# An on-chip sort of the edges in place of their ranks and scatters in a graph layer kernel

## The chip, the cores and the metric

The kernel runs on one core of one Trainium2 chip. A core has five engines with their own instruction streams: TensorE (PE; weight loads PEld), VectorE (DVE), ScalarE (ACT), GpSimd (POOL) and SyncE (SP), and 16 DMA engines. The metric is the device time of one execution in microseconds. The time before is 3346.89 us, the median of 3 runs (3345.89 to 3353.51).

## The reference

One layer of a graph network over 6250 rows of 512 float32 and 100000 edges (src is the row that receives, dst the row that is read; the edges come sorted by dst):

```
xn  = layernorm(x)
agg = segment_sum(xn[dst], src)                      # 100000 edges
gnn = relu(xn @ self_w.T + self_b + agg @ neigh_w.T + neigh_b)
h0  = layernorm(xn, g1, be1)
q, k, v = sigmoid(h0 @ Wq + bq), sigmoid(h0 @ Wk + bk), h0 @ Wv + bv
mix = flow_attention(q, k, v) @ Wo + bo              # needs the sums of q and k over all rows
mix = (xn + mix) plus a GELU block of 256 hidden units on its layernorm
x   = x + gnn + mix
x   = x + mixture_of_experts(layernorm(x))           # 8 experts, top 2
```

The result is the last x, 6250 x 512.

## The kernel before

The rows stand in 49 tiles of 128 (the last has 106). Code is written by hand for each engine, with semaphores; a helper `stages` runs the named parts of a tile with an offset in tiles, as a loop of two tiles per turn. The stages follow each other with a barrier between them:

- First stage (0 to 224 us, lines 289 to 643). The 100000 edges lie as 128 partitions x 782 edges, `srcs` and `dsts`. A bucket is a tile of destination rows; each bucket is padded to whole edge tiles of 128, 834 in all. VectorE finds the rank of every edge in its bucket within its partition: for 25 pairs of buckets, `steps_of` (L525), a running sum (L543) and `placed_of` (L532). TensorE adds the results (L458) and the counts over partitions; 50 look-ups (L590, TensorE L470) give each edge the start of its bucket. The statistics of the rows of x (L597) are taken between the look-ups. From rank and start come `place_i` and `records` (dst, row in bucket). Behind them stand the tile numbers (L622, L625, L627), the bias matmuls (L487 to L492) on TensorE, and on VectorE the low parts `wlo` of five weights (L634) and the copies L639 to L642. The high parts `whi` are made by ScalarE (L502). The weights, biases and x are loaded by SP's queue. GpSimd takes powers for the row scales (L445) and starts the scatters.
- The scatters: GpSimd sends 782 indirect DMAs of 128 records of 8 bytes (L212) into the table `rec_d` in device memory. They are spread over four stages: 17 in the first, 306 in the product stage, 323 in the attention stage, 136 in the mix stage.
- Product stage (224 to 660, L646 to L782). Per tile VectorE makes XN (L708), TensorE transposes it (PT, L752), ScalarE makes the high part XH (L769) and VectorE the low part XL (L714); TensorE computes q, k, v with 3 x 12 matmuls of 128x512 (L177), one PSUM bank for each of PB_q, PB_k, PB_v; VectorE adds the biases (L721, L726), ScalarE takes the sigmoids (L776), and VectorE adds Q and K to `qsum` and `ksum` (L734, L737). SP loads X and stores xn, q, k, v.
- Attention stage (660 to 1195), mix stage of 26 tiles (1195 to 1459), gather stage (1459 to 2545). In the last, SP reads the table back from `rec_d`; for 139 turns GpSimd gathers 6 edge tiles of 128 rows (L1598), VectorE makes one-hot matrices from the row numbers `row_f` (L1708), TensorE multiplies (L1629) and VectorE adds to the aggregate (L1721); the other 23 mix tiles run between.
- The mixture of experts (2545 to 3351).

Of the kernel before, what the change touches and what calls it, by code (L numbers as in the profile page):

```python
# [1 line left out]

# [5 lines left out]
I32 = mybir.dt.int32  # L8
# [49 lines left out]
def stages(eng, tiles, *parts, first=0, period=2, peel=0):  # L58
# [12 lines left out]
    looped = max(0, (tiles - 1 - high - start) // period * period)  # L71
    for t in range(first - high, start):
        turn(t, t % period)
    if looped:
        with eng.Fori(start, start + looped - period + 1, period) as i:
            for q in range(period):
                turn(i + q if q else i, (start + q) % period)
    for t in range(start + looped, tiles - low):
        turn(t, t % period)

def gps_layer_kernel(nc, x, src, dst, self_wT, self_b, neigh_wT, neigh_b, Wq, bq, Wk, bk, Wv, bv, Wo, bo,
# [21 lines left out]
    NOROW = 200  # L104
    RT = ETILES + 2
    PAIRS = (TILES + 1) // 2
    PACK = 4096
    PADS = 4
    assert RT % PADS == 0 and RT % 2 == 0
    assert 0 < FILL < EJ < PACK and FILL <= P and EJ % 2 == 0 and TILES % 2 == 1  # L110
# [19 lines left out]
    rec_d = dram("rec_d", [RT * P, 2], I32)  # L130
# [69 lines left out]
    def scatter_step(e, dest, places, recs, rows, columns, to, rec, first, scat, f_slot):  # L200

        def scatter(t, s):
            if not (isinstance(t, int) and t < 2):
                e.wait_ge(scat.sems[s], scat.freed(t, s))
            column = bass.ds(columns * t + first, columns)
            e.tensor_copy(to[s][0:rows, 0:columns], places[0:rows, column]).then_inc(f_slot.sem, 1)
            e.tensor_copy(rec[s][0:rows, 0:2 * columns], recs[0:rows, column, :].rearrange("p j w -> p (j w)"))\
                .then_inc(f_slot.sem, 1)
            e.wait_ge(f_slot.sem, f_slot.after(t))
            e.tensor_tensor(pace[:, 1:2], zeros[:, 0:1], zeros[:, 1:2], ALU.add)  # L210
            for j in range(columns):
                e.indirect_dma_start(dest, bass.IndirectOffsetOnAxis(to[s][0:rows, j:j + 1], 0),  # L212
                                     rec[s][0:rows, 2 * j:2 * j + 2], None).then_inc(scat.sems[s], 16)

        return scatter

    def scatter_records(e, dest, places, recs, rows, columns, to, rec, first, turns, scat, f_slot):

        scatter = scatter_step(e, dest, places, recs, rows, columns, to, rec, columns * first, scat, f_slot)  # L220
        for t in range(min(turns, 2)):
            scatter(t, t)
        if turns > 2:
            stages(e, turns, (0, scatter), first=2)
        for t in range(max(0, turns - 2), turns):
            e.wait_ge(scat.sems[t % 2], scat.after(t, t % 2))

    with top:

        G = Scope()  # L230
        SCAT = 17
        SCAT_TURNS = EJ // SCAT
        SCAT_A, SCAT_B, SCAT_C = 1, 18, 19
        SCAT_E, SCAT_LAST = 4, 34
# [3 lines left out]
        EARLY_TURNS = SCAT_LAST - FRONT  # L238
        assert EARLY_TURNS > 0 and EARLY_TURNS % 2 == 0 and FUSED * STEPS < ETILES // GRP
        assert SCAT_E * SCAT_LAST == SCAT * (SCAT_TURNS - SCAT_A - SCAT_B - SCAT_C)  # L240
        assert SCAT * SCAT_TURNS == EJ
# [22 lines left out]
        place_i = Held.sb("place_i", [P, EJ], I32)  # L264
        records = Held.sb("records", [P, EJ, 2], I32)
        to8 = Held.two("to8", [P, SCAT], I32)
        rec8 = Held.two("rec8", [P, 2 * SCAT], I32)
# [8 lines left out]
        names = ("q", "k", "v", "neigh", "self")  # L276
        late, early = ("neigh", "self"), ("q", "k", "v")
        whi, wlo, raw_of = {}, {}, {}
# [11 lines left out]
        raw = [raw_of[n] for n in names]  # L290
        bias_all = A.sb("bias_all", [P, 3, D])
        S = Scope()
        ones_e = S.sb("ones_e", [P, EJ])
        counts = S.sb("counts", [P, PAIRS, 2])
        counts_i = S.sb("counts_i", [P, PAIRS, 2], I32)
        packed = S.sb("packed", [P, PAIRS])
        packed_i = S.sb("packed_i", [P, PAIRS], I32)
        base = S.sb("base", [P, 2 * PAIRS])
        srcs = S.sb("srcs", [P, EJ], I32)
        dsts = S.sb("dsts", [P, EJ], I32)  # L300
        pair_i = S.sb("pair_i", [P, EJ], I32)
        odd_i = S.sb("odd_i", [P, EJ], I32)
        pair = S.sb("pair", [P, EJ])
        bucket = S.sb("bucket", [P, EJ])
        step = S.sb("step", [P, EJ])
        steps = S.two("steps", [P, EJ])
        rank = [S.sb(f"rank{s}", [P, EJ]) for s in range(3)]
        placed = S.two("placed", [P, EJ])
        high = pair_i
        ranks_i = odd_i  # L310
# [5 lines left out]
        rec_pad = S.sb("rec_pad", [P, RT // PADS, 2], I32)  # L316
        XG = 3
        x_turns = TILES // XG
        xs = S.two("xs", [P, XG, D])
# [3 lines left out]
        upper = S.sb("upper", [P, P])  # L323
        upper_incl = S.sb("upper_incl", [P, P])
        tile_no = S.sb("tile_no", [P, RT])
        padded = S.sb("padded", [P, TILES])
        padded_i = S.sb("padded_i", [P, TILES], I32)
        ends = S.sb("ends", [P, TILES])
# [14 lines left out]
        s_pad = sem("s_pad")  # L343
        s_padout = sem("s_padout")
# [3 lines left out]
        s_lo = sem("s_lo")  # L348
        s_biasv = sem("s_biasv")
        s_edge = sem("s_edge")  # L350
        s_step = sem("s_step")
        s_scan = sem("s_scan")
        s_placed = sem("s_placed")
        s_posmm = sem("s_posmm")
        s_total = sem("s_total")
        s_count = sem("s_count")
        s_look = sem("s_look")
        s_lookmm = sem("s_lookmm")
        s_rec = sem("s_rec")
# [3 lines left out]
        f_slot = flow("f_slot_a", 2)  # L363
        scat = transfers("scat_a", SCAT, credit=0)
        xs_in = transfers("xs_in")
        f_xs = flow("f_xs", XG)
        weights = {"neigh": neigh_wT, "self": self_wT, "q": Wq, "k": Wk, "v": Wv}
        folded = {"neigh": False, "self": False, "q": True, "k": True, "v": True}
        HALF = EJ // 2
        LOOKED = 2 * PAIRS  # L370

        def halves(a):
            return a[:, :].rearrange("p (h n) -> p h n", h=2)

        with nc.Block() as block:

            @block.sync
            def _(e):
                give_credit(e, [xs_in, f_xs, f_slot])
# [7 lines left out]
                e.dma_start(gcol[:, :], g1).then_inc(s_small, 16)  # L387
                e.dma_start(bcol[:, :], be1).then_inc(s_small, 16)
                for i, b in enumerate((self_b, neigh_b, bq, bk, bv)):
                    e.dma_start(brow[i:i + 1, :], b.rearrange("(a n) -> a n", a=1)).then_inc(s_small, 16)  # L390
                for i, n in enumerate(names):
                    e.dma_start(raw[i][:, :, :], weights[n].rearrange("(c p) n -> p c n", p=P)).then_inc(s_raw[i], 16)
                e.wait_ge(s_pad, 2)
                for r in range(PADS):
                    e.dma_start(rec_d.rearrange("(p r t) w -> r p (t w)", p=P, r=PADS)[r],
                                rec_pad[:, :, :].rearrange("p t w -> p (t w)")).then_inc(s_padout, 16)

                def load_x(t, s):
                    e.wait_ge(f_xs.sem, f_xs.freed(t))
                    e.dma_start(xs[s][:, :, :], x[bass.ds(XG * P * t, XG * P), :]  # L400
                                .rearrange("(g p) d -> p g d", p=P)).then_inc(xs_in.sems[s], 16)

                stages(e, x_turns, (0, load_x))
                e.wait_ge(f_xs.sem, f_xs.freed(x_turns))
                e.dma_start(xs[x_turns % 2][0:TAIL, 0, :], x[(TILES - 1) * P:N, :])\
                    .then_inc(xs_in.sems[x_turns % 2], 16)

            @block.gpsimd
            def _(e):
                e.memset(srcs[:, EJ - FILL:EJ], TILES * P).then_inc(s_fill, 1)  # L410
                e.memset(dsts[:, EJ - FILL:EJ], 0).then_inc(s_fill, 1)
                e.memset(ones_e[:, :], 1.0).then_inc(s_cons, 1)
# [3 lines left out]
                e.memset(base[:, TILES:TILES + 1], float(ETILES * P)).then_inc(s_cons, 1)  # L416
                e.wait_ge(s_cons, 5)
                e.affine_select(out=ident[:, :], in_=ident[:, :], compare_op=ALU.not_equal, fill=1.0, base=0,
                                pattern=[[-1, P]], channel_multiplier=1).then_inc(s_consd, 1)
                e.affine_select(out=upper[:, :], in_=ones[:, :], compare_op=ALU.is_gt, fill=0.0, base=0,  # L420
                                pattern=[[1, P]], channel_multiplier=-1).then_inc(s_consd, 1)
# [4 lines left out]
                e.memset(rec_pad[:, :, 0], 0).then_inc(s_pad, 1)  # L426
                e.memset(rec_pad[:, :, 1], NOROW).then_inc(s_pad, 1)
# [9 lines left out]
                e.wait_ge(s_cons, 13)  # L437
# [68 lines left out]
            def _(e):  # L506
# [21 lines left out]
                def placed_of(j):  # L528
                    e.wait_ge(s_scan, j + 1)
                    if j >= 2:  # L530
                        e.wait_ge(s_posmm, j - 1)
# [1961 lines left out]
```

## Time and profile before

The profiled execution has a span of 3350.8 us, 3.9 us over the median of the runs; no other time of that execution is recorded, so the span is taken for it.

| engine | busy us | share of the span |
|---|---|---|
| TensorE | 2842.3 | 85% |
| TensorE weight loads | 1862.5 | 56% |
| VectorE | 2230.0 | 67% |
| ScalarE | 601.4 | 18% |
| GpSimd | 2284.7 | 68% |

| group of instructions | count | busy us | mean ns |
|---|---|---|---|
| scatter of records, L212, GpSimd | 782 | 886.8 | 1134 |
| gather of rows, L1598, GpSimd | 834 | 793.4 | 951 |
| rank steps, L525, VectorE | 25 | 23.6 | 946 |
| rank sums, L543, VectorE | 25 | 44.4 | 1774 |
| rank selection, L532, VectorE | 25 | 24.1 | 963 |

An engine's busy share is a mean over stages with different limits; within a stage the rows further down show what an instruction waited for. A busy TensorE is one that has matmuls under way, not one at its peak. A row of the trace gives the mean duration of one instruction, the idle time of the engine just before, and behind an arrow what ended it.

### The profile page before, as it was taken

The numbers are of one execution on the slowest core, as the hardware profiler recorded it, in microseconds if no ns is written. First come the engines' busy times: TensorE is split into PE (matmuls) and PEld (weight loads), VectorE is DVE, ScalarE is ACT, GpSimd is POOL, SyncE is SP. The second block draws the span as 40 slices with busy tenths as digits, with TensorE's granted clock in tenths as the row PEclk, the third lists the DMA queues.
The fourth block names the chain that finished last, engine by engine and source line by source line (L and its number), as shares of the span: only waits on it lengthen the run. The fifth ranks groups of instructions, "written<-read, shape, count | busy, mean of one in ns | idle before, by whom it ended". The sixth has DMA issues, their size and how long they took to land. (4 is left out here: it accounts for less than half of the span.)

```text
span 3350.8 us, 49802 instructions
## 1 busy us (share of the span) xinstructions
PE 2842.3 (85%) x11444; PEld 1862.5 (56%) x11445; DVE 2230.0 (67%) x3560; ACT 601.4 (18%) x1069; POOL 2284.7 (68%) x2884
## 2 busy tenths in 40 slices
PE   5869999989888939968888988888888686799898
PEld 2438888745467727743433433343343584687687
DVE  9945555476576537857777777777776568566566
ACT  1003333201111113310000000000000343233233
POOL 0077777588888877757777777777777783565565
PEclk7979999999989969989999999999999556899999
DMA  2414444465566454447777767777777673576564
GB/s 101 132 50 154 154 150 153 145 217 198 206 211 215 164 204 132 134 149 217 220 212 218 219 209 218 213 223 212 217 224 181 216 256 100 175 260 230 163 196 145
DMA packets 283792, 619.17 MB, mean 185 GB/s; under 512 B 57671, under 2 KB 62800, under 8 KB 283625
## 3 DMA queue, kind: packets, MB, share of 16 engines
q0 software_dynamic: 120416, 316.67, 31.9%
q1 hardware_dynamic: 135656, 249.51, 21.9%
q10 hardware_dynamic: 27552, 51.39, 4.2%
q14 instruction: 141, 1.15, 0.1%
q8 instruction: 27, 0.44, 0.1%
HBM read 461.65 MB, written 161.39 MB: 186 GB/s over the span
## 5 line engine op out<-in xcount | busy, mean ns | idle before, releaser
L212 POOL DMA_INDIRECT rec_d<-rec,to x782 | 886.8, 1134 | 229.3 <-issue 226.0
L1598 POOL DMA_INDIRECT gathered<-y_d,from x834 | 793.4, 951 | 234.0 <-issue 219.6
L1629 PE MATMUL PA<-gathered,onehot 128*128 128x512 f32 x1668 | 831.2, 632 | 80.2 <-DMA gathered<-y_d,from 67.2
L1721 DVE TENSOR_TENSOR agg<-agg,PA 128x512 f32 x834 | 571.9, 686 | 222.8 <-PE PA L1629 145.8
L1629 PEld LDWEIGHTS PA<-gathered,onehot 128*128 128x128 f32 x1668 | 303.2, 198 | 517.8 <-issue 261.4
L1708 DVE TENSOR_TENSOR onehot<-PC,row_f 128x768 f32<-128x768 f32 x139 | 132.3, 952 | 82.5 <-PE PA L1629 82.5
L2433 DVE TENSOR_TENSOR ZLm<-PTZm,ZHm 128x512 fp32r<-128x512 f32 x112 | 77.4, 691 | 151.2 <-ACT ZHm L2411 151.2
L2366 PE MATMUL PHm<-e_hi,ZHm 128*128 x448 | 137.6, 307 | 4.8 <-DVE ZLm L2433 4.5
L2330 POOL DMA_INDIRECT ZX<-zx_d,from_m x112 | 111.0, 991 | 28.2 <-issue 19.3
L2366 PE MATMUL PHm<-e_hi,ZLm 128*128 x448 | 126.2, 282 | 0.0
L2366 PE MATMUL PHm<-e_lo,ZHm 128*128 x448 | 126.1, 281 | 0.0
L445 POOL TENSOR_TENSOR st_b<-st_a,consts 128x49 f32<-128x49 f32 x1 | 0.4, 439 | 166.8 <-DVE st_a L197 166.8
L1073 DVE TENSOR_REDUCE dots<-QA 128x56 f32<-128x3584 f32 x28 | 108.5, 3876 | 0.1
L2384 PE MATMUL PYm<-e_hi,HHm 128*128 x224 | 99.8, 445 | 9.6 <-DVE HLm L2453 4.4
L1058 DVE TENSOR_TENSOR SOc<-PW,bias_self 128x512 f32<-128x512 f32 x49 | 33.7, 688 | 105.7 <-PE PW L177 105.7
L726 DVE SCALAR_TENSOR_TENSOR V<-PB_v,r_all,bias_all 128x512 f32<-128x512 f32 x49 | 36.8, 751 | 99.2 <-PE PB_v L177 99.2
L1688 ACT ACTIVATE AH<-PM 128x512 fp32r<-128x512 f32 x23 | 13.7, 597 | 494.0 <-PE PM L1646 494.0
L721 DVE SCALAR_TENSOR_TENSOR KT<-PB_k,r_all,bias_all 128x512 f32<-128x512 f32 x49 | 36.8, 751 | 92.1 <-PE PB_k L177 92.1
L2366 PEld LDWEIGHTS PHm<-e_hi,ZHm 128*128 128x128 f32 x448 | 85.0, 190 | 22.0 <-issue 15.1
L2405 ACT ACTIVATE HBm<-HBm,w_m 128x256 f32<-128x256 f32 x112 | 57.1, 510 | 219.5 <-DVE HBm L2427 219.5
L2375 PE MATMUL PTZm<-ident,ZX 128*128 128x128 f32 x448 | 69.9, 280 | 31.1 <-DMA ZX<-zx_d,from_m 30.9
L2339 POOL TENSOR_TENSOR pace<-zeros 128x1 f32<-128x1 f32 x112 | 21.6, 193 | 108.3 <-DVE ZX L2448 108.2
(448 smaller groups left out, 6772.8 us busy)
## 6 DMA issues: line engine op xcount, KB each, us to landing
Qc<-q_d SPq DMA_DIRECT2D x14, 1792.0 KB, 17.1
Kc<-k_d SPq DMA_DIRECT2D x14, 1792.0 KB, 10.5
gathered<-y_d,from POOLq DMA_INDIRECT x834, 3.8
xn_d<-XN SPq DMA_DIRECT2D x49, 256.0 KB
q_d<-Q SPq DMA_DIRECT2D x49, 256.0 KB, 2.0
k_d<-K SPq DMA_DIRECT2D x49, 256.0 KB
v_d<-V SPq DMA_DIRECT2D x49, 256.0 KB, 2.0
XNc<-xn_d ACTq DMA_DIRECT2D x49, 256.0 KB, 5.6
```

Of the source, the lines that this page charges most:

```text
L212: e.indirect_dma_start(dest, bass.IndirectOffsetOnAxis(to[s][0:rows, j:j + 1], 0), rec[s][0:rows, 2 * j:2 * j + 2], None).then_inc(scat.se ...
L1073: e.tensor_reduce(dots[s][:, :, i * H:(i + 1) * H], heads(QA), AX.X, ALU.add)\
L1598: e.indirect_dma_start(gathered[s][j][:, :], None, y_d, bass.IndirectOffsetOnAxis(from8[s][:, j:j + 1], 0))\
L1629: e.matmul(PA[j][:, :], onehot[s][:, j, :], gathered[s][j][:, :], start=True, stop=True)\
L1708: e.tensor_tensor(onehot[s][:, :, :], PC[:, :].unsqueeze(1).broadcast_to([P, GRP, P]), row_f[:, bass.ds(GRP * t, GRP)].unsqueeze(2).broadc ...
L1721: e.tensor_tensor(rows, rows, PA[j][:, :], ALU.add).then_inc(f_add.sem, 1)
L2330: e.indirect_dma_start(ZX[s][:, :], None, table, bass.IndirectOffsetOnAxis(from_m[:, s:s + 1], 0))\
L2366: mm = e.matmul(PH[s % 2][:, 0:HID], a[:, s % 2, c, :], b[:, bass.ds(n, 1), c, :].rearrange("p e n -> p (e n)"), start=(c == 0 and i == 0) ...
L2375: mm = e.transpose(PTZ[s % 2][:, c, :], ZX[s][:, c * P:(c + 1) * P], ident[:, :])
L2384: mm = e.matmul(PY[s % 2][:, :], a[:, s % 2, m, :], b[:, bass.ds(n, 1), m, :].rearrange("p e n -> p (e n)"), start=(m == 0 and i == 0), st ...
L2405: e.activation(HB[:, s % 2, :], HB[:, s % 2, :], ACT.Relu, scale=w_m[:, s:s + 1])\
L2433: e.tensor_tensor(ZL[:, s % 2, :, :], PTZ[s % 2][:, :, :], ZH[:, s % 2, :, :].bitcast(F32), ALU.subtract).then_inc(f_zl.sem, 1)
```

## The change

First stage. The ranks, the look-ups, `place_i`, `records` and the padding of `rec_d` go. ScalarE now issues the loads of gcol, bcol, the bias rows and the weights, and then counts: 49 `Sign` activations over the 782 sources of a partition, each with its sum as accumulated output and each behind the one before. VectorE makes one 32-bit key of each edge (bucket and row, dst, and bits that make it a positive normal float), 1024 per partition with pad keys; it takes the statistics of 30 tiles of x, waits for the counts, makes the pad keys, and takes the other 19 statistics with 15 compare steps between them. On TensorE the bias matmuls come ahead of the small products of the tile numbers. The low parts of neigh_w and self_w go to GpSimd. `nmean_all` = -mean x scale is new.

Product stage. The 131072 keys (128 x 1024) are sorted by a bitonic network: 10 levels within a partition, 7 levels across partitions. A compare step is one minimum and one maximum over 512 keys per partition:

```
def compare(e, below, above, low, high):
    e.wait_ge(s_sort, sorted_to[0])
    e.tensor_tensor(low, below, above, ALU.min).then_inc(s_sort, 1)
    e.tensor_tensor(high, below, above, ALU.max).then_inc(s_sort, 1)
    sorted_to[0] += 2

stages(e, TILES, (1, low_part), (0, sort_on), (0, q_with_bias), (0, sort_on), (0, k_with_bias),
       (0, sort_on), (0, v_with_bias), (0, sort_on), (-1, sums), rolled=False)
for _ in sort:
    pass
```

In levels 2 to 10 the first step of a level reads one half of each pair backwards. Across partitions the keys are scaled by +1 or -1 by partition, transposed in blocks of 32 x 32 on VectorE (`turn_blocks`) for distances up to 16 partitions, and transposed as 128 x 128 by TensorE (`move_keys`, eight transposes into the two PSUM banks PSK) beyond that; a slot stays empty until the planned turn of such a move (`move_due`). XN moves to ScalarE (`normal`: Identity with bias and scale per row). The instruction streams of VectorE and TensorE are written out for all 49 tiles (`rolled=False`). Behind the loop VectorE turns the sorted keys into `from_t` (row to gather) and `row_f`.

```
-                stages(e, TILES, (2, front), (-1, sums), (1, low_part), (0, back))
-            @block.gpsimd
-                scatter_records(e, rec_d, place_i, records, P, SCAT, to8, rec8, SCAT_A, SCAT_B, scat, f_slot)
+                def move_keys(i):
+                    done, of, _ = moves[i]
+                    e.wait_ge(s_sort, done)
+                    for c in range(KEYS // P):
+                        mm = e.transpose(PSK[c // C][:, c % C, :], keys[of][:, c * P:(c + 1) * P], ident[:, :])
+                    mm.then_inc(s_moved, 1)
+                for b in range(TILES):
+                    if b:
+                        e.wait_ge(s_past, b)
+                    e.activation(past[:, :], srcs[:, :], ACT.Sign, bias=bucket_ends[:, b:b + 1], scale=2.0,
+                                 accum_out=pasts[:, b + 1:b + 2]).then_inc(s_past, 1)
+                early_steps = row_levels(e, range(1, EARLY_LEVELS + 1), 0)
+                for b in range(EARLY_TILES, TILES):
+                    x_statistics(range(b, b + 1))
+                    sort_on()
+                def row_levels(e, levels, n):
+                    for level in levels:
+                        d = 1 << level - 1
+                        for far in (True, *[False] * (level - 1)):
+                            back = slice(None, None, -1 if far and d > 1 else None)
+                            compare(e, key_halves(n, 0, d), key_halves(n, 1, d)[:, :, back],
+                                    key_halves(n + 1, 0, d), key_halves(n + 1, 1, d)[:, :, back])
+                            d, n = d // 2, n + 1
+                            yield
+                def merge_levels(e, levels, n):
+                    for level in levels:
+                        c = level - ROW_LEVELS
+                        across = 1 << c - 1
+                        e.tensor_scalar(keys[(n + 1) % 2][:, :], keys[n % 2][:, :], turns_of[:, c:c + 1], None, ALU.mult)
+                        n += 1
+                        if level <= BLOCK_LEVELS:
+                            turn_blocks(e, n)
+                            yield from near_steps(e, across, n + 1)
+                            turn_blocks(e, n + 1 + c)
+                        else:
+                            yield from move_due(n)
+                            moved(e, n + 1)
+                            yield from near_steps(e, across, n + 1)
+                            yield from move_due(n + 1 + c)
+                            moved(e, n + 2 + c)
+                        n += 2 + c
+                        yield from near_steps(e, KEYS // 2, n)
+                        n += ROW_LEVELS
...
```

Later stages. All scatters go, and in the gather stage the read of the table and its cast; `from_t` and `row_f` are there already. Some buffers of later stages now lie in the keys' memory. Within a bucket the edges now stand by destination row and then by dst, where they stood by dst.

## Rows read from the trace of the kernel before

**Rows 1.** Busy time by stage (columns: stretch, its length, busy us of each engine, PEclk, DMA share, GB/s).

```profile
0.00:224.00 224.00, 150.91 (x346) 71.43 (x347) 180.69 (x269) 12.90 (x21) 47.44 (x53) 0.82 0.27 88
224.00:660.00 436.00, 426.79 (x1961) 352.24 (x1961) 224.60 (x343) 150.31 (x193) 323.39 (x360) 0.99 0.46 148
1459.00:2545.00 1086.00, 932.67 (x2470) 423.13 (x2470) 798.26 (x1353) 43.87 (x88) 804.05 (x978) 0.95 0.71 216
15.00:20.00 5.00, 1.75 (x3) 1.15 (x4) 5.00 (x6) 5.00 (x10) 0.00 (x0) 1.00 1.05 387
```

**Rows 2.** First stage, groups of VectorE's and GpSimd's instructions (as the page's part 5).

```profile
L543 DVE TENSOR_TENSOR_SCAN rank<-ones_e,steps 128x782 f32<-128x782 f32 x25 | 44.4, 1774 | 0.1
L597 DVE BATCH_NORM_STATS2 stats<-xs 128x6 f32<-128x512 f32 x48 | 33.0, 688 | 1.2 <-DMA xs<-in_x_dram 0.2
L590 DVE TENSOR_SCALAR placed<-bucket,base 128x782 f32<-128x782 f32 x50 | 31.3, 625 | 3.8 <-PE ps_pos L470 1.3
...
L445 POOL TENSOR_TENSOR rs_all<-st_b,consts 128x49 f32<-128x49 f32 x1 | 8.4, 8419 | 0.1
```

**Rows 3.** First stage in order of time (start us, us, engine, line; idle before in brackets).

```profile
6.88 0.98 DVE L512 TENSOR_SCALAR pair_i<-srcs 128x782 int32<-128x782 int32 x1 [5.55 <-DMA dsts<-in_dst_dram]
...
182.97 2.07 PE L487 MATMUL ps_bias<-brow,row_is 5*128 5x512 f32 x2
...
204.17 2.74 DVE L634 SCALAR_TENSOR_TENSOR wlo_q<-raw_q,gcol,whi_q 128x512 fp32r<-128x512 f32 x4 [24.13 <-PE ps_bias L492]
...
218.48 1.74 DVE L642 COPY bias_all<-ps_bias 128x1536 f32<-128x1536 f32 x1
```

**Rows 4.** Product stage in order of time, one turn.

```profile
301.66 0.60 PE L752 MATMUL PT<-ident,XN 128*128 128x128 f32 x4
...
301.98 0.75 DVE L726 SCALAR_TENSOR_TENSOR V<-PB_v,r_all,bias_all 128x512 f32<-128x512 f32 x1 [2.09 <-PE PB_v L177]
...
302.02 0.48 PE L177 MATMUL PB_q<-whi_q,XH 128*128 128x512 f32 x1
...
302.64 0.54 DVE L708 TENSOR_SCALAR XN<-X,mean_all,rs_all 128x512 f32<-128x512 f32 x1
...
303.10 0.68 DVE L734 TENSOR_TENSOR qsum<-qsum,Q 128x512 f32<-128x512 f32 x1
...
303.70 0.68 DVE L737 TENSOR_TENSOR ksum<-ksum,K 128x512 f32<-128x512 f32 x1
...
310.30 0.60 PE L752 MATMUL PT<-ident,XN 128*128 128x128 f32 x4
```

**Rows 5.** End of the attention stage in order of time.

```profile
1180.49 0.69 DVE L1175 TENSOR_TENSOR wmix_lo<-PW,wmix_hi 128x512 fp32r<-128x512 f32 x1 [0.17 <-ACT wmix_hi L1035]
...
1189.99 0.97 POOL L212 DMA_INDIRECT rec_d<-rec,to  x1 [0.31 <-issue]
```

**Rows 6.** Start of the gather stage in order of time.

```profile
1465.83 0.60 DVE L1700 CAST row_f<-table 128x834 f32<-128x834 int32 x1 [10.02 <-DMA table<-rec_d]
...
1467.90 1.52 POOL L1598 DMA_INDIRECT gathered<-y_d,from  x1 [0.58 <-issue]
```

**Rows 7.** Groups of ScalarE's instructions, whole span.

```profile
L1936 ACT ACTIVATE both<-PLG 128x16 f32 x44 | 7.1, 162 | 0.0
...
L502 ACT ACTIVATE whi_q<-raw_q,gcol 128x512 fp32r<-128x512 f32 x4 | 2.6, 711 | 0.0
...
L1385 ACT ACTIVATE w_hi<-w_raw,g2col 128x256 fp32r<-128x256 f32 x4 | 1.7, 496 | 42.6 <-issue 42.6
```

**Rows 8.** Waits in the gather stage (engine line, waited for: us, times, longest).

```profile
DVE agg L1721 <- DVE agg L1721: 63.8, 251, 0.6
```

**Rows 9.** First stage, VectorE's small operations on 49 columns.

```profile
L187 DVE TENSOR_TENSOR mean_all<-stats 128x49 f32<-128x49 f32 x1 | 0.2, 242 | 0.0
...
L195 DVE TENSOR_TENSOR st_a<-st_a,st_b 128x49 f32<-128x49 f32 x1 | 0.2, 213 | 0.0
```

**Rows 10.** Waits in the mix stage.

```profile
POOL sc_e L1312 <- DVE mv_e L1466: 10.6, 15, 1.7
```

More of the change, by code:

```diff
@@ L1 @@
 from contextlib import ExitStack
+from itertools import chain
 import concourse.bass as bass
@@ L55, in give_credit, with stages @@
                 eng.sem_inc(sem, f.credit)
-def stages(eng, tiles, *parts, first=0, period=2, peel=0):
+def stages(eng, tiles, *parts, first=0, period=2, peel=0, rolled=True):
     low, high = min(a for a, _ in parts), max(a for a, _ in parts)
@@ L198, in row_statistics @@
         assert STATISTICS_OPS == 7
[L200 to L226, printed above, removed]
     with top:
         G = Scope()
[L231 to L234, printed above, removed]
         FUSED = 23
@@ L289, in gps_layer_kernel @@
                 bias_self = Wn.sb("bias_self", [P, D])
-        raw = [raw_of[n] for n in names]
         bias_all = A.sb("bias_all", [P, 3, D])
         S = Scope()
[L293 to L298, printed above, removed]
         srcs = S.sb("srcs", [P, EJ], I32)
         dsts = S.sb("dsts", [P, EJ], I32)
[L301 to L310, printed above, removed]
+        past = S.sb("past", [P, EJ])
+        pasts = S.sb("pasts", [P, TILES + 1])
+        bucket_ends = S.sb("bucket_ends", [P, TILES])
+        counts = S.sb("counts", [P, TILES])
+        missing = S.sb("missing", [P, TILES], I32)
+        filled = S.sb("filled", [P, TILES], I32)
+        bucket_bits = S.sb("bucket_bits", [P, TILES], I32)
+        lane = S.sb("lane", [P, 1])
+        lane_i = S.sb("lane_i", [P, 8], I32)
+        turns_i = S.sb("turns_i", [P, 8], I32)
+        shifts = S.sb("shifts", [P, 8], I32)
         gcol = S.sb("gcol", [P, C])
@@ new lines, in turn_blocks, with move_due @@
+        def turn_blocks(e, n):
+            e.wait_ge(s_sort, sorted_to[0])
+            e.transpose(keys[(n + 1) % 2][:, :], keys[n % 2][:, :]).then_inc(s_sort, 1)
+            sorted_to[0] += 1
+        BLOCK_LEVELS = ROW_LEVELS + 5
+        EARLY_LEVELS = 5
+        EARLY_STEPS = EARLY_LEVELS * (EARLY_LEVELS + 1) // 2
+        ROW_STEPS = ROW_LEVELS * (ROW_LEVELS + 1) // 2
+        SLOTS = 4
+        moves = []
+        slot = [0]
+        def move_due(n):
+            moves.append((sorted_to[0], n % 2, slot[0] // SLOTS + 2))
+            while slot[0] <= SLOTS * moves[-1][2] and slot[0] < SLOTS * TILES:
+                yield
@@ L393, in _ @@
[L393 to L401, printed above, removed]
@@ L474, in _ @@
-                e.wait_ge(s_edge, 16)
+                e.wait_ge(s_consd, 3)
+                e.wait_ge(s_count, 2)
+                e.matmul(ps_e[:, 0:TILES], ones[:, :], counts[:, :], start=True, stop=True)
+                e.matmul(ps_e[0:TILES, 128:129], counts[:, :], ones[:, 0:1], start=True, stop=True).then_inc(s_emm, 1)
+                e.wait_ge(s_small, 16 * 7)
+                e.wait_ge(s_wide, C)
+                for i in range(2):
+                    e.matmul(ps_bias[:, 0, :], row_is[:, i, :], brow[:, :], start=(i == 0), stop=(i == 1))
@@ new lines, in _ @@
+                for i, n in enumerate(early):
+                    e.wait_ge(s_raw[names.index(n)], 16)
+                    e.matmul(ps_bias[:, i + 1, :], row_is[:, i + 2, :], brow[:, :], start=True, stop=False)
+                    for c in range(C):
+                        mm = e.matmul(ps_bias[:, i + 1, :], be_wide[:, c, :], raw_of[n][:, c, :], start=False,
+                                      stop=(c == C - 1))
+                mm.then_inc(s_biasmm, 1)
+                e.wait_ge(s_edge, 3)
@@ L760, in back, with normal @@
                         split_products(e, PB[n][:, :], XH[s], XL[s], whi[n], wlo[n], C).then_inc(f_prod.sem, 1)
-                stages(e, TILES, (1, front), (0, back))
+                stages(e, TILES, (0, moves_at), (1, front), (0, back), rolled=False)
+                for i, (_, _, turn) in enumerate(moves):
+                    if turn >= TILES:
+                        move_keys(i)
             @block.scalar
             def _(e):
+                def normal(t, s):
+                    e.wait_ge(x_in.sems[s], x_in.after(t, s))
+                    e.wait_ge(xn_out.sems[s], xn_out.freed(t, s))
+                    e.wait_ge(f_pt.sem, f_pt.freed(t))
+                    e.activation(XN[s][:, :], X[s][:, :], ACT.Identity, bias=nmean_all[:, bass.ds(t, 1)],
+                                 scale=rs_all[:, bass.ds(t, 1)]).then_inc(f_xn.sem, 1)
                 def front(t, s):
@@ L804, in gps_layer_kernel @@
         wo_raw = K[turns7 % 2]
-        XN = Cs.two("XNc", [P, D])
+        XN = [keys[0][:, b * D:(b + 1) * D] for b in range(2)]
         XH = Cs.two("XHc", [P, C, P], F32R)
@@ L1207, in gps_layer_kernel @@
         X = Es.two("Xe", [P, D])
-        XN = Es.two("XNe", [P, D])
+        XN = [keys[1][:, b * D:(b + 1) * D] for b in range(2)]
         Y = Es.two("Ye", [P, D])
         XM = Es.two("XMe", [P, D])
-        QS = Es.two("QSe", [P, D])
+        QS = [keys[0][:, b * D:(b + 1) * D] for b in range(2)]
         U = Es.sb("Ue", [P, D])
@@ L1314, in root @@
                     e.tensor_tensor(rs[s][:, :], sc[:, :], mhalf, ALU.pow).then_inc(f_rs.sem, 1)
-                def root_of_front(t, s):
-                    if not isinstance(t, int) or t < FRONT:
-                        root(t, s)
-                stages(e, SCAT_LAST, (0, scatter), (-EARLY_TURNS, root_of_front))
-                for s in range(2):
-                    e.wait_ge(scat.sems[s], scat.after(SCAT_LAST - 1 - s, (SCAT_LAST - 1 - s) % 2))
+                stages(e, FRONT, (0, root))
             @block.tensor
```

446 lines of the change are left out of this document (206 added, 240 removed).

## The prediction

> **What bounds the kernel now.** I read the busy times by stage first [rows 1]: the first stage (to 224 us) has VectorE busy 180.69 of 224 us and TensorE 150.91; the product stage (224 to 660) has TensorE busy 426.79 of 436 us. The groups of VectorE's instructions in the first stage come next [rows 2]: 25 scans of 1774 ns, 50 look-ups of 625 ns, and an x statistic of 688 ns for each tile. The order of time [rows 3] shows that nothing overlaps this chain: VectorE starts on the edges at 6.88, TensorE starts the bias matmuls at 182.97 behind the last edge product, VectorE resumes at 204.17 after 24.13 us of waiting for them, and its last copy ends at 218.48 + 1.74 = 220.2. So the first stage is one chain, mostly the ranks. In the product stage a turn is the distance of two PT transposes, 310.30 - 301.66 = 8.64 us [rows 4], and TensorE has no gap; VectorE has room (224.60 busy of 436 [rows 1]). GpSimd's scatters lie beside other work in the middle stages, except at the end of the attention stage: VectorE's last operation ends at 1180.49 + 0.69 = 1181.18, GpSimd's last scatter at 1189.99 + 0.97 = 1190.96 [rows 5]. At the start of the gather stage VectorE waits 10.02 us for the edge table from memory and the first gather goes out at 1467.90 [rows 6].
>
> **First stage.** Removed: ranks, look-up, places and records. Added: 49 Sign activations on ScalarE, each waiting for the one before. A Sign's length at 782 elements is not in the trace. Two activations with a pointer scale give the slope: (711 - 496) ns over 256 elements, 0.84 ns each, so 711 + 270 x 0.84 = 938 ns [rows 7]. A wait on the engine's own last instruction cost VectorE 63.8 / 251 = 0.25 us [rows 8]; I take that for ScalarE. The read of the sum is the unknown: nothing if it goes with the write, one more small activation, 0.16 us [rows 7], if it is an operation. So a Sign takes 0.94 to 1.35 us with 1.45 as the outer bound if it also has to be waited for; I take 1.19. Start: the edges are on chip at 6.88 [rows 3], but ScalarE first issues the twelve small loads and the five weights that SP issued; I take 12 us. Signs end at 12 + 49 x 1.19 = 70.3 (58 to 83).
>
> Meanwhile VectorE makes keys and the first 30 x statistics (30 x 0.69 = 21 us), which are hidden, and so are the loads: 88 GB/s x 224 us = 19.7 MB need 51 us at the 387 GB/s of a full stretch [rows 1]. Then, in one chain on VectorE: counts, pad keys and the scaling of the keys, 4 us (eight small operations at 0.21 [rows 9] with some waits of 0.25, and one of 1024 columns at 1.1); 19 statistics at 0.6 start to start and 15 early compare steps of two 0.60 operations [rows 4], 29.4 us; row statistics (seven operations like those of [rows 9]) and four be_wide, 2.3 us: 106. The bias matmuls now wait for be_wide, and VectorE's end_col sits behind them since TensorE runs its small product after them. They took 204.17 - 182.97 = 21.2 us after an idle TensorE [rows 3]; TensorE is idle before them again: 127. end_col, tile_no and their products, 1.5 us. Twelve wlo at 0.66, 8 us: 137. The three copies 3.3 us: 140, where it was 220.2. That is -80, with -65 to -92 as the ends of the Sign's length. GpSimd's eight wlo are hidden: their inputs are ready some 14 us after the Signs, at 84, and at four times VectorE's 2.74 / 4 = 0.69 us [rows 3] they end by 106; its two power operations of 8.4 us [rows 2] fit beside the bias matmuls. If that cover failed they would add at most their own 17 us.
>
> **Product stage.** XN goes to ScalarE, which has 150.31 busy of 436 us [rows 1]: one more activation of 0.71 us [rows 7] per turn is hidden. VectorE gets four slots a turn, one behind each of low_part, q, k and v; a slot is a compare step, one minimum and one maximum over 128x512 f32. By the rules of the code 196 slots hold 138 compares, 10 block transposes, 7 scales, 4 double copies from PSUM and 37 empty slots; in tiles 0 to 29 all four are filled. The trace has this: an STT from PSUM starts 302.64 - 301.98 = 0.66 us before the next operation, a 128x512 add 303.70 - 303.10 = 0.60 us, although its own duration is 0.68 [rows 4]. A full turn is then 0.60 + 3 x 0.66 + 2 x 0.60 + 8 x 0.60 = 8.58 us against TensorE's 8.64. TensorE stays the bound by a hair, and VectorE may lag by some 5 us before TensorE misses a bank (each product bank is wanted again one turn after it was filled, less its own third of the turn). Waits do not add: two compares have another operation between them.
>
> The Trainium skill, page "VectorE: DVE Perf Modes", section "The DRAIN you can't avoid", says that a next VectorE operation does not start until the pipeline is empty; by it a turn would cost the sum of the durations. The rows of this case have the next operation 0.08 us ahead of the end of the one before; the sum by the page is the first rival below.
>
> Added on the path: four moves of eight transposes on TensorE inside the loop. Four transposes start 302.02 - 301.66 = 0.36 us ahead of the next product [rows 4], so 4 x 0.72 = 2.9 us. A fifth move and seven operations (two copies, row numbers, addresses) come after the last product: about 5 us of VectorE's, of which 2 lie beside the last store: 3. The block transposes of 128x1024 are in no row: 1.1 us if they go like two copies of 512 at 0.54 [rows 4], twice that at worst, or 11 us over ten. I add 3 for jitter: +9 in all, range +3 to +30.
>
> **Later stages.** Without scatters the attention stage ends when VectorE does: 1190.96 - 1181.18 = -9.8 [rows 5]. In the mix stage GpSimd's roots wait for VectorE's statistics, 10.6 us in 15 tiles [rows 10], and not these for the scatters: -1 (0 to -5). In the gather stage the table is on chip: the cast (0.60) and the 10.02 us wait go, and the iota and one copy stay: -5 (-4 to -7) [rows 6]. The edges of a bucket now stand by destination row, so one gather reads 128 scattered rows instead of ascending ones; the stage has its DMA engines busy to 0.71 [rows 1] and I cost this at nothing (0 to +15).
>
> **Sum.** -80 + 9 - 9.8 - 1 - 5 = -87 on the span of 3350.8 us, and the profiled execution lies 3.9 us over the median of 3346.89: 3264 - 4 = 3260.
>
> **Rivals.**
> 1. VectorE becomes the bound of the product stage, because operations follow at their durations: 3 x 0.75 + 11 x 0.68 = 9.73 us a turn [rows 4], +1.1 over 30 full turns less the lag of 5 us, +28, and some +6 to +12 in the later full stretches: about 3295. For it: there is no reserve in the 8.58. Against: the starts 0.60 us apart [rows 4]. Chance 0.22.
> 2. On the slower side: compares run at half rate, since their halves are read in short runs or backwards. A 49-column add that reads every sixth value took 242 ns where one that reads neighbours took 213 [rows 9], 0.6 ns per value; on 512 that is +0.3 us, and if both operands and the output pay, a minimum takes 1.2 us. Then a full turn costs 13.4, +4.8 over 40 full turns, +192, and +18 in the first stage: about 3470. It decides from +2.5 us a turn on, 0.3 us an operation, where it eats the 87. Against: only the steps with a distance of one or two have such short runs, most compare long runs. Chance 0.05. The Trainium skill, page "SBUF — State Buffer", section "Door 1: The DMA port swizzle", says two hits in a 16-byte line are enough for full rate, which a stride of two f32 has; no run here shows it yet for a minimum.
> 3. The Signs cost 1.45 us and wait for slower loads: +13 to +20 in the first stage, about 3275. Chance 0.1.
> 4. The scattered gathers become the bound of the 1086 us of the gather stage; at 0.71 DMA share their packets must take 40% longer to show, and 50% longer to cost 80 us: about 3345. Chance 0.03, no difference.
>
> The forecast as worked out has 0.6.
>
> **How the numbers follow.** 3260 is that of the likeliest case. The range takes the shortest Sign (-12 and -10 for the rest) at 3238 and rival 1 with the long Sign at 3312; outside lie rivals 2 and 4 and odd ends, together under 0.2. A measurement of this kernel tells 0.3%, 10 us, from no change (its runs lie 0.2% apart): faster 0.92, same 0.03, slower 0.05.
>
> **What would show it.** Right: Signs of 1.1 to 1.2 us from about 12 to 70; the first X load of the product stage near 144; its PT transposes 8.6 to 8.8 us apart with VectorE busy nearly throughout; the first gather about 5 us after the start of its stage. Wrong: turns of 9.7 us or more with TensorE waiting on XL or on a bank (rivals 1 and 2), minimum rows far over 0.68 us, a first stage over 160 us, or gaps of TensorE on gathered rows.

## The result and the profile after

The changed kernel takes 3225.18 us (median of 4 runs, 3222.09 to 3227.42) where the kernel before, on the same chip, takes 3350.16: a ratio of 0.9629, 95% interval 0.9615 to 0.9643. That is 125 us less. I had forecast 87 us less, 3260, with 3238 as the low end, so the direction was right and the size was not. The profiled execution has a span of 3222.1 us, 128.7 under that of before.

Where the time went is a subtraction of marks: the first instruction of each stage in both traces (the first load of X, GpSimd's first memset, SP's first weight load, GpSimd's iota, and in the gather stage the first and the last of the 23 roots `sc_f`, one per mix tile).

| stretch | before | after | difference | forecast |
|---|---|---|---|---|
| first stage | 224.6 | 145.0 | -79.6 | -80 |
| product stage | 435.3 | 444.4 | +9.1 | +9 |
| attention stage | 537.0 | 525.3 | -11.7 | -9.8 |
| mix stage | 262.4 | 257.9 | -4.5 | -1 |
| gather stage, to the first root | 31.6 | 24.8 | -6.8 | -5 |
| gather stage, 22 passes of the loop | 1068.1 | 1034.0 | -34.1 | 0 |
| the rest | 791.8 | 790.7 | -1.1 | 0 |
| span | 3350.8 | 3222.1 | -128.7 | -87 |

Six rows of seven are as forecast, within 4 us; one, for which no step of the prediction stood, holds almost all that was missing. A pass of that loop (6 turns and one mix tile) took 48.55 us and takes 47.00.

The busy times of the changed kernel by stage, in the columns of [rows 1]: TensorE is as full in the product stage, VectorE went from 224.60 to 383.55 there, and the granted clock of the gather stage rose from 0.95 to 0.99.

```profile
0.00:145.00 145.00, 23.45 (x44) 8.83 (x45) 76.60 (x133) 63.69 (x119) 37.06 (x40) 0.96 0.36 130
145.00:589.00 444.00, 431.38 (x2000) 356.81 (x2000) 383.55 (x602) 183.17 (x242) 0.00 (x0) 0.98 0.41 145
...
1372.60:2458.00 1085.40, 962.90 (x2560) 409.56 (x2560) 822.61 (x1398) 45.86 (x92) 844.69 (x1014) 0.99 0.75 221
```

The first stage in order of time, against [rows 3]: the Signs start at 16.56, one every 1.07 us; the counts follow at 69.04; the bias matmuls run from 110.42, VectorE resumes at 131.45 after 21.18 us, and X is asked for at 145.01.

```profile
5.43 4.59 ACTq L542 DMA_DIRECT2D raw_neigh<-in_L_gnn_neigh_w_dram  x1
...
10.05 5.13 ACTq L542 DMA_DIRECT2D raw_self<-in_L_gnn_self_w_dram  x1
...
16.56 0.95 ACT L550 ACTIVATE past<-srcs,bucket_ends 128x782 f32<-128x782 int32 x1
17.41 0.19 ACT L550 ACTIVATION_READ_ACCUMULATOR past<-srcs,bucket_ends 128x1 f32 x1
17.63 0.95 ACT L550 ACTIVATE past<-srcs,bucket_ends 128x782 f32<-128x782 int32 x1
...
69.04 0.21 DVE L595 TENSOR_TENSOR counts<-pasts 128x49 f32<-128x49 f32 x1 [26.88 <-ACT past L550]
...
110.42 3.75 PE L517 MATMUL ps_bias<-brow,row_is 5*128 5x512 f32 x4 [39.90 <-DVE be_wide L637]
...
131.45 0.15 DVE L640 COPY end_col<-ps_e 49x1 f32<-49x1 f32 x1 [21.18 <-PE ps_e L527]
...
141.69 1.74 DVE L657 COPY bias_all<-ps_bias 128x1536 f32<-128x1536 f32 x1
...
145.01 3.93 SPq L705 DMA_DIRECT2D X<-in_x_dram  x3
```

The product stage, against [rows 4]: transposes of X 8.65 us apart, VectorE's operations 0.60 apart although each lasts 0.68, and at the end the first and the last operation of the tail behind the last tile.

```profile
299.65 0.60 PE L788 MATMUL PT<-ident,XN 128*128 128x128 f32 x4
308.30 0.60 PE L788 MATMUL PT<-ident,XN 128*128 128x128 f32 x4
...
302.32 0.68 DVE L762 TENSOR_TENSOR ksum<-ksum,K 128x512 f32<-128x512 f32 x1
302.92 0.68 DVE L733 TENSOR_TENSOR XL<-PT,XH 128x512 fp32r<-128x512 f32 x1
303.52 0.68 DVE L335 TENSOR_TENSOR keys<-keys 128x512 f32<-128x512 f32 x1
304.12 0.68 DVE L336 TENSOR_TENSOR keys<-keys 128x512 f32<-128x512 f32 x1
...
583.08 1.98 DVE L420 COPY keys<-PSK 128x512 f32<-128x512 f32 x2
...
587.80 0.59 DVE L436 TENSOR_SCALAR from_t<-from_t 128x834 int32<-128x834 int32 x1
```

The groups of the sort in this stage (count, busy us, mean ns, idle before): the minima and maxima last 0.68 us on the mean and 0.69 at most, whatever their distance; a block transpose lasts 1.23.

```profile
L336 DVE TENSOR_TENSOR keys<-keys 128x512 f32<-128x512 f32 x138 | 94.3, 683 | 0.0
L335 DVE TENSOR_TENSOR keys<-keys 128x512 f32<-128x512 f32 x138 | 93.9, 680 | 0.0
L360 DVE STREAM_TRANSPOSE keys<-keys 128x1024 f32<-128x1024 f32 x10 | 12.3, 1232 | 0.0
```

The gather stage, against [rows 6]: the iota starts at 1372.62, the first gather goes out at 1374.41, 1.79 us behind it, where it was 8.58.

```profile
1372.62 0.24 POOL L1614 IOTA block_mask<- 128x128 f32 x1 [18.43 <-POOLq L145]
...
1374.41 1.26 POOL L1623 DMA_INDIRECT gathered<-y_d,from  x1 [0.66 <-issue]
```

The 34 us are in the loop. One pass of VectorE's loop ends with `from` (indices) and the next begins with `onehot`. First the kernel before, at one of these borders, in order of time:

```profile
2014.30 0.69 DVE L1721 TENSOR_TENSOR agg<-agg,PA 128x512 f32 x1 [0.25 <-DVE agg L1721]
2014.90 0.16 DVE L1714 COPY from<-table 128x6 int32 x1
2018.50 0.96 DVE L1708 TENSOR_TENSOR onehot<-PC,row_f 128x768 f32<-128x768 f32 x1 [3.43 <-PE PA L1629]
```

The same border in the changed kernel:

```profile
1997.92 0.69 DVE L1743 TENSOR_TENSOR agg<-agg,PA 128x512 f32 x1 [0.26 <-DVE agg L1743]
1998.53 0.17 DVE L1736 COPY from<-from_t 128x6 int32 x1
1998.76 0.96 DVE L1730 TENSOR_TENSOR onehot<-PC,row_f 128x768 f32<-128x768 f32 x1
```

The trace puts the 3.43 us down to a matmul of TensorE. But the semaphore that this onehot waits for counts the products of two turns earlier, and the trace has the last of those done at 2013.6: TensorE was long ready. The `from` just ahead of it waits for the same count, and it had run at 2014.90. So the cause is something else, and no row of an engine shows it. The DMA queues do: one of them carries the transfers that fetch instructions. The line of that queue (packets, MB, share of 16 engines) over the gather stage, in the kernel before:

```profile
q14 instruction: 109, 0.89, 0.3%
```

and in the changed kernel:

```profile
q14 instruction: 5, 0.04, 0.0%
```

109 packets of 8192 bytes are about five in each of 22 passes, and one of them falls inside each of the 21 gaps. In the gap shown, from 2015.06 to 2018.50:

```profile
q14 instruction: 1, 0.01, 0.6%
```

The groups of the stage say the same in sum: the onehot waited 82.5 us in the kernel before, 3.9 us at each of 21 borders, and 1.4 us in all in the changed one. Not all of that reached the end of the stage: over the 22 passes the additions to the aggregate waited 191.3 us in the kernel before and 240.9 in the changed one, so some 50 us of the 81 were waits that only changed their place.

### The profile page after: what moved, and what is told of

It is laid out like the page before. It is cut to its first block and busy times, and to the rows that moved or that the text cites. A ratio compares the mean times of both kernels' runs of the same rounds, so it can differ in the third digit from the quotient of the medians.

```text
span 3222.1 us, 47703 instructions
## 1 busy us (share of the span) xinstructions
PE 2716.3 (84%) x11182; PEld 1777.0 (55%) x11183; DVE 2281.6 (71%) x3682; ACT 684.4 (21%) x1216; POOL 1373.7 (43%) x1895
## 5 line engine op out<-in xcount | busy, mean ns | idle before, releaser
L1623 POOL DMA_INDIRECT gathered<-y_d,from x834 | 804.8, 965 | 234.5 <-issue 204.6
L1654 PEld LDWEIGHTS PA<-gathered,onehot 128*128 128x128 f32 x1668 | 279.2, 190 | 551.3 <-DVE agg L1743 310.5
L1350 POOL TENSOR_TENSOR sc_e<-mv_e,consts 128x1 f32<-128x1 f32 x26 | 11.6, 444 | 728.0 <-DVE mv_e L1498 728.0
L336 DVE TENSOR_TENSOR keys<-keys 128x512 f32<-128x512 f32 x153 | 108.7, 711 | 0.0
L335 DVE TENSOR_TENSOR keys<-keys 128x512 f32<-128x512 f32 x153 | 105.8, 692 | 0.0
L2461 DVE SCALAR_TENSOR_TENSOR ZX<-e2b_rows,slot_w,ZX 128x512 f32<-128x512 f32 x112 | 84.3, 753 | 14.4 <-issue 7.6
```

Source lines behind the costliest of these rows:

```text
L335: e.tensor_tensor(low, below, above, ALU.min).then_inc(s_sort, 1)
L336: e.tensor_tensor(high, below, above, ALU.max).then_inc(s_sort, 1)
L1623: e.indirect_dma_start(gathered[s][j][:, :], None, y_d, bass.IndirectOffsetOnAxis(from8[s][:, j:j + 1], 0))\
L1654: e.matmul(PA[j][:, :], onehot[s][:, j, :], gathered[s][j][:, :], start=True, stop=True)\
```

## The experiments

Theory F: the 34 us are VectorE's refetched loop code. The diff touches no line of the loop that could do this; it changes how many instructions stand ahead of it. Rival O: the new order of the edges, or the earlier first gather, sets another rhythm.

**e1: the kernel before, its loop moved.** 64 memsets of one column, placed where VectorE waits 10 us for the table.

```
+                for i in range(64):
+                    e.memset(padding[:, i:i + 1], 0.0)
                 e.wait_ge(s_table, 16)
```

> The kernel before with 64 tiny VectorE memsets put ahead of its gather stage, where VectorE waits 10 us for the table anyway; they only move the code of VectorE's gather loop by 64 instructions. Theory F (in the kernel before the loop's code, 314 instructions, lies so that part of it is fetched again in each of its 22 passes, and VectorE stands still about 3.9 us at each branch back): a pass takes 47.0 instead of 48.55 us, the 109 instruction fetches of the stage fall to about 5, and the time falls by 34 us, to 3316. Rival O (the 34 us come from the new order of the edges or the earlier first gather): a pass stays at 48.5 us and the time at 3350.

Measured: 3313.04 us, ratio 0.9891 to the kernel before (0.9874 to 0.9907), 37 us less. A pass takes 46.88 us. The instruction queue over the stage:

```profile
q14 instruction: 6, 0.05, 0.0%
```

and VectorE's onehots in it, with 1.5 us of waiting in all:

```profile
L1711 DVE TENSOR_TENSOR onehot<-PC,row_f 128x768 f32<-128x768 f32 x136 | 129.3, 950 | 1.5
```

With 64 instructions that do nothing the old kernel is 1.1% faster, with the old order of edges and the late first gather. Rival O has nothing left to explain: passes of 46.88 us with edges in ascending order against 47.00 in the new order.

**e2: the changed kernel, its loop moved back.** 218 memsets ahead of the wait for the Signs.

```
+                for i in range(218):
+                    e.memset(padding[:, i:i + 1], 0.0)
                 e.wait_ge(s_past, TILES)
```

> The changed kernel with 218 tiny VectorE memsets in the first stage, beside the 26.9 us in which VectorE waits for the Signs; by the count of the program's instructions the gather loop then lies at the same place of a 256-instruction block as in the kernel before. Theory F: a pass of the gather loop goes from 47.0 to 48.5 us, fetches in the stage from 3 to about 110, the time from 3225 to 3259. Rival O: 3225, no change beyond 3 us.

Measured: 3261.87 us, ratio 0.9738 (0.9722 to 0.9754), 37 us over the changed kernel's 3225. A pass takes 48.74 us; the first stage is unchanged (145.3), so the memsets cost nothing where they stand. The instruction queue over the stage:

```profile
q14 instruction: 110, 0.90, 0.3%
```

and the onehots, which wait as in the kernel before:

```profile
L1733 DVE TENSOR_TENSOR onehot<-PC,row_f 128x768 f32<-128x768 f32 x136 | 129.5, 952 | 80.7 <-PE PA L1657 80.7
```

Theory F holds in both directions. With the loop well placed on both sides, the change itself is worth 3313.0 - 3225.2 = 88 us; badly placed on both sides, 3350 - 3262 = 88. My sum was 87. (The two single executions of the table give more: without the loop's row it comes to 94.6.)

**e3: two more additions per tile on VectorE in the product stage,** to see whether TensorE was the bound by as little as I had said.

```
                 def sums(t, s):
                     rows = rows_of(t)
+                    for to in extra:
+                        if extras[0] >= 2:
+                            e.wait_ge(s_extra, extras[0] - 1)
+                        e.tensor_tensor(to[:, :], zeros[:, :], zeros[:, :], ALU.add).then_inc(s_extra, 1)
+                        extras[0] += 1
```

> The changed kernel with two more 128x512 additions on VectorE in each of the 49 tiles of the product stage (into a buffer that nobody reads). Theory: VectorE's operations follow 0.60 us apart and a full turn was 8.58 us against TensorE's 8.64, so a turn becomes 9.78 us, and the stage grows by 1.14 x 30 less the 5 us that VectorE may lag, 29 us, to at most 41. Rival (VectorE had been the bound already): +1.2 in every full turn from the first on, 1.2 x 40 = 48 us. Rival (VectorE has far more room than I worked out): no change. The 98 more instructions also move the gather loop's code; what that does is read from its own stage.

Measured: 3289.94 us, ratio 0.9827 (0.9811 to 0.9844). The 65 us over the changed kernel are of two kinds. The product stage takes 472.9 us for 444.4, +28.5, where 29 was worked out. TensorE was the bound at first: the second to the fifth turn still take 8.65 us, the sixth 9.07, and only when the lag that VectorE may have is used up do they take up to 9.8. One such turn in VectorE's order, from XL to XL:

```profile
300.70 0.67 DVE L736 TENSOR_TENSOR XL<-PT,XH 128x512 fp32r<-128x512 f32 x1
...
310.50 0.67 DVE L736 TENSOR_TENSOR XL<-PT,XH 128x512 fp32r<-128x512 f32 x1
```

The other +35 are the gather loop again, which the 98 extra instructions had pushed into a bad place: 48.60 us a pass, with 110 instruction packets in the stage. That was not aimed at, and it is one more case for theory F.

The granted clock of TensorE in the gather stage goes with the stall as well, as a mean over the stage: 0.95 in the kernel before, 0.96 in e2 and e3, 0.99 in the changed kernel and in e1. e1 and e2 add nothing but instructions on VectorE, so the lower clock came with the stall and was no separate cause. How much of the 34 us is the clock's, no run separates.

**v1: the first stage reordered.** The profile of the changed kernel shows one chain behind the Signs (26.88 us of waiting, then 19 statistics, then 21.18 us of waiting for the bias matmuls, then twelve wlo), though half of it needs no Sign.

```
+                e.wait_ge(s_small, 16 * 7)
+                for c in range(C):
+                    e.tensor_scalar(be_wide[:, c, :], ones[:, :], bcol[:, c:c + 1], None, ALU.mult)...
+                x_statistics(range(TILES))
+                row_statistics(e, stats, mean_all, st_a, st_b, s_stat)
                 e.wait_ge(s_past, TILES)
...
+                for i, n in enumerate(early):
+                    for c in range(C):
+                        sort_on()
+                        e.scalar_tensor_tensor(out=wlo[n][:, c, :], ...)
```

On TensorE the bias matmuls go ahead of the counts, on GpSimd the powers ahead of the low parts, and SP loads neigh_w and self_w behind x.

> The changed kernel with its first stage reordered: be_wide and all 49 statistics ahead of the wait for the Signs, the bias matmuls ahead of the counts on TensorE, the powers ahead of the low parts on GpSimd, the wlo and copies between the compare steps, the loads of neigh_w and self_w behind those of x on SP's queue so that the Signs start earlier. Theory (the 21 us of bias matmuls, 8 of wlo, 11 of statistics were one chain behind the Signs): the Signs start near 9 instead of 16.6 us, the product stage starts near 100 to 110 instead of 145, the time falls by 35 to 45 us, to about 3185. Rival (the x loads or GpSimd's powers become the bound): less than 20 us gained.

Measured: 3187.84 us, ratio 0.952 (0.9504 to 0.9536), 37 us under the changed kernel; on a second chip 3190.69, 0.9503 (0.949 to 0.9517). The Signs start at 7.89 (expected near 9), the product stage at 103.9 (105.7 on the second chip, where 104 was expected).

> The early-bias version once more, beside the one with the low parts on VectorE on the same chip: 3185 to 3188 again, the product stage starting near 104.

**v2: the low parts of neigh_w and self_w on VectorE.** In the changed kernel four compare steps took 1.16 and 1.75 us an operation instead of 0.68, from 78.44 to 91.2. GpSimd worked on its eight subtractions from 77.03 to 90.76:

```profile
77.03 7.04 POOL L495 TENSOR_TENSOR wlo_neigh<-raw_neigh,whi_neigh 128x512 fp32r<-128x512 f32 x4 [70.42 <-ACT whi_neigh L556]
...
78.44 1.16 DVE L335 TENSOR_TENSOR keys<-keys 128x512 f32<-128x512 f32 x1
79.52 1.75 DVE L336 TENSOR_TENSOR keys<-keys 128x512 f32<-128x512 f32 x1
81.20 0.68 DVE L589 BATCH_NORM_STATS2 stats<-xs 128x6 f32<-128x512 f32 x1
...
84.03 6.73 POOL L495 TENSOR_TENSOR wlo_self<-raw_self,whi_self 128x512 fp32r<-128x512 f32 x4
```

In v1 GpSimd's work moved to 74.75, and the slow operations moved with it, to 75.14; the first fast one starts at 88.49, and GpSimd is done at 88.01:

```profile
74.75 6.59 POOL L507 TENSOR_TENSOR wlo_neigh<-raw_neigh,whi_neigh 128x512 fp32r<-128x512 f32 x4
...
76.81 1.74 DVE L335 TENSOR_TENSOR keys<-keys 128x512 f32<-128x512 f32 x1
78.47 1.74 DVE L336 TENSOR_TENSOR keys<-keys 128x512 f32<-128x512 f32 x1
...
88.49 0.67 DVE L336 TENSOR_TENSOR keys<-keys 128x512 f32<-128x512 f32 x1
```

The second execution of v1, on the other chip, shows the reverse. The two engines work beside each other again, VectorE's operations stay at 0.67 to 0.73 us, and GpSimd's first subtraction takes 18.6 us, nearly until VectorE is done at 95.76; each of the others takes 1.26. The second fence has the view by tile (shortest, median and longest in ns, first and last start in us).

```profile
77.09 22.27 POOL L507 TENSOR_TENSOR wlo_neigh<-raw_neigh,whi_neigh 128x512 fp32r<-128x512 f32 x4
...
78.23 0.67 DVE L335 TENSOR_TENSOR keys<-keys 128x512 f32<-128x512 f32 x1
78.83 0.67 DVE L336 TENSOR_TENSOR keys<-keys 128x512 f32<-128x512 f32 x1
```

```profile
L507 POOL TENSOR_TENSOR wlo_neigh<-raw_neigh,whi_neigh x4: 1257/1257/18607, 77.1 to 98.1; 128x512 fp32r<-128x512 f32 x4
```

```
-                for i, n in enumerate(late):          (GpSimd)
+                for i, n in enumerate(late):          (VectorE, behind its own low parts)
                     for c in range(C):
                         e.wait_ge(s_hi, C * (len(early) + i) + c + 1)
                         e.tensor_tensor(wlo[n][:, c, :], raw_of[n][:, c, :], whi[n][:, c, :].bitcast(F32), ...)
```

> The early-bias version with the eight low parts of neigh_w and self_w moved from GpSimd to VectorE, behind its own. Theory (while GpSimd works on them, VectorE's operations with two operands from on-chip memory go at 1.67 us instead of 0.60, some 8 of them, +8.5 us): the slow operations vanish, eight operations of 0.60 come, the product stage starts 3 to 4 us earlier, near 100, and the time is 3 to 4 us lower, about 3184. Rival (the slow operations come from ScalarE's work at the same time or from the data): they stay at 1.7 us, and the product stage starts 5 us later.

Measured: 3187.40 us beside v1's 3190.69 in the same runs, ratio 0.95 (0.9487 to 0.9514) to the kernel before. The product stage starts at 102.2 (expected near 100); in v1 it was 103.9 and, beside v2, 105.7. No compare step of the first stage is slow:

```profile
L336 DVE TENSOR_TENSOR keys<-keys 128x512 f32<-128x512 f32 x15 | 10.3, 685 | 0.0
L335 DVE TENSOR_TENSOR keys<-keys 128x512 f32<-128x512 f32 x15 | 10.1, 676 | 0.0
```

The expectation has only half of it. ScalarE's work and the data are the same as in v1, so the rival is out: it takes the two engines together. But in the v1 that stands beside v2 it was GpSimd that paid, with its last subtraction done at 104.24, and not VectorE. What decides which of the two is held up, these runs do not show. The 3 us of time are within what a measurement can tell, so as a kernel v2 is v1's equal. Both beat the changed kernel by 1.2%.

## Why the prediction was right in most steps and wrong in its sum

- **First stage, -80 (measured -79.6).** The Sign was taken at 1.19 us and is 1.07: the activation 0.95 (worked out as 0.938 from the slope of [rows 7]), the read of the sum an operation of its own of 0.19, and the two overlap by some 0.1; the 0.25 us for the wait, borrowed from VectorE [rows 8], is not there. The start was 16.6 us and not 12, since the queue took 4.59 and 5.13 us for the last two weights and a table load of 1.28 us stood ahead of the first Sign. The two errors nearly cancel: the Signs end at 69 (70.3 forecast). The compares cost 6 us more than worked out, beside GpSimd; the bias matmuls took 21 us as read from [rows 3]. So VectorE's last copy ends at 143.4 where 140 was worked out, 77 us earlier than before and not 80. The other 3 us lie between that copy and the first load of X, 4.4 us before and 1.6 now, which the prediction had not counted. That the row agrees to 0.4 us is partly luck.
- **Product stage, +9 (+9.1).** TensorE stayed the bound, by the hair that was named: 8.64 us a turn before and 8.65 now, and e3 shows that 1.2 us more on VectorE come out as 9.80 a turn and as 28.5 us, the lag of 5 us included. The block transposes were 1.23 us each, near the lower bound. The sizes behind the turn were less exact: the four turns with a move of keys take 9.52, 0.87 us each where 0.72 was worked out, and what follows the last transposes of X grew by 5.5 us where 3 was. The 3 us put down for jitter made up for it, so the agreement to 0.1 us is luck.
- **Attention, mix, start of the gather stage: -15.8 (-23.0).** The scatters' tail went as [rows 5] had it, and 2 us more: the next stage began 6.0 us behind the last scatter, and now begins 3.6 behind VectorE's last operation. The mix stage was at the far end of its range (0 to -5); why is open.
- **Gather stage's loop: 0 (-34.1). This is the step that failed.** The prediction put the stage at "-5 (-4 to -7)", all of it at the start, and then cost the order of the edges at nothing. The second was right (e1). The 22 passes of the loop had no term, so they stood at nothing without a reason: it was taken for granted that a loop whose code doesn't change keeps its time. The runs show a pass of 48.55 us going to 47.00, because VectorE's loop code came to lie where it isn't fetched again in each pass. The sign of it stood in the profile of before: onehots that waited 82.5 us for a product long done, and a stage with 109 instruction packets where the others have 3 to 15. I read neither as a cost that a diff elsewhere could remove or bring back.
- **Rivals.** 1 (operations follow at their durations) is out: 0.60 apart at 0.68 each, 9.80 in e3 and not 11.1. The section of the Trainium skill that the prediction cites for it (page "VectorE: DVE Perf Modes", section "The DRAIN you can't avoid") also says that a next operation that is not held starts earlier, and the trace agrees with that. 2 (compares at half rate) is out: 680 and 683 ns over 138 steps, the backward ones among them. 3 is out by its price (1.07); the later start that it named came, by 4.6 us, and the shorter Sign made up for it. 4 is out: the gathers land in 3.7 us (median) where it was 3.8. No rival stood on the faster side, and so the low end, 3238, was only that of the shortest Sign and 10 us for the rest.

The Trainium skill, page "Runtime: NRT & Kernel Launch", section "Instruction fetch mechanics", says that instructions stream through a small buffer with sequential prefetch and that a taken branch whose target isn't in the current window waits for a fetch. The traces agree with the stall, 3.4 us at one border and 3.9 us in the mean. No run here shows the section's blocks of 256 instructions; the packets of that queue have 8192 bytes each.

What decides is the place of the loop, and not its length, which is 314 instructions and the branch back in all of them. Counted over VectorE's instructions in the program, the loop starts at instruction 942 (before), 1710 (e2) and 1590 (e3) where it stalls, and at 1006 (e1), 1492 (after), 1491 (v1) and 1499 (v2) where it doesn't. The remainders by 128 are 46, 46, 54 against 110, 84, 83, 91, and those by 256 are 174, 174, 54 against 238, 212, 211, 219. Either parts the two kinds, so seven places show no rule, and it stays open.

## What to carry to other kernels

A change that adds or removes instructions of an engine moves every later loop of that engine, and a loop of some hundred instructions can gain or lose a few microseconds in each pass by that alone: compare the instruction fetches of the two traces, stage by stage, before a difference is given to the change. A wait that the profile ascribes to an engine that was long done, at the border of a loop's passes, is the place to look. And a turn worked out from measured distances (0.60 us between starts) and not from durations (0.68) came out right here: 9.78 us for e3, measured 9.80, where the durations give 11.1. Last, a sum that agrees can be made of errors that cancel, as in the first two stages here: compare the terms.

## What the runs showed of the hardware

- VectorE's operations with two operands from on-chip memory and GpSimd's subtractions, which read on-chip memory, hold each other up. In v1 VectorE's went at 1.67 us from start to start instead of 0.60, and GpSimd's took 1.71 instead of the 1.26 that they take when VectorE is idle. In the second execution of v1 VectorE's went on at 0.60 to 0.66, and one of GpSimd's took 18.6 us. Statistics, with one operand, kept 0.68 beside GpSimd in the changed kernel. Moving GpSimd's eight operations to VectorE was no loss. The Trainium skill, page "SBUF — State Buffer", section "Who interferes with whom", names this pair: a VectorE operation with two on-chip inputs contends with a GpSimd operation that reads on-chip memory. The traces agree; the prediction had called GpSimd's work hidden and so missed 6 us of the first stage.
- An activation with an accumulated sum is two operations of ScalarE, 0.95 and 0.19 us, 1.07 from start to start.
- A refetch at a loop's border held VectorE for 3.9 us, and 1.55 us of that in each pass (34.1 over 22) reached the end of the stage; the rest came off the waits of the additions in the same loop.
